# A two-layer graph network on one core: TensorE's gather table in 14 groups of 7 blocks, and another order of the second layer's supertile

**Profile.** One profiled execution on the slowest core, in us unless ns is written; L12 is line 12 of the kernel. 1 busy time (PEld: TensorE's weight loads), 2 busy tenths in 40 slices (PEclk: granted clock), 3 DMA queues, 4 the chain that ended last, 5 costly groups with the idle time before them and its releaser, 6 DMA issues.

```text
span 7218.7 us, 180305 instructions
## 1 busy us (share of the span) xinstructions
PE 6572.0 (91%) x51990; PEld 3516.5 (49%) x51990; DVE 5359.5 (74%) x12939; ACT 2896.0 (40%) x12716; POOL 5075.2 (70%) x5373
## 2 busy tenths in 40 slices
PE   5999999999999999978999999999999999999997
PEld 2555555555555555544444444444444444444444
DVE  5665566666556666557888888888888888888887
ACT  1222222222222222235555555555555555555555
POOL 5777777777777777766666666666666666666664
PEclk9999999999999999988999999999999999999998
DMA  3111111111111111112111111111111111111111
GB/s 88 26 27 26 26 26 26 26 26 26 26 26 26 26 26 26 27 16 48 32 32 32 32 31 32 32 32 32 33 31 32 32 32 32 32 32 31 32 32 28
DMA packets 352383, 224.29 MB, mean 31 GB/s; under 512 B 114250, under 2 KB 349338, under 8 KB 351721
## 3 DMA queue, kind: packets, MB, share of 16 engines
q0 software_dynamic: 170080, 87.42, 9.5%
q1 hardware_dynamic: 182274, 136.54, 7.3%
HBM read 218.43 MB, written 5.12 MB: 31 GB/s over the span
## 4 chain that ended last, share of the span: by engine, by line
DVE 33%; POOL 27%; issue 25%; DVEq 6%; PE 6%; POOLq 1%; ACT 1%; DMA 0%; SPq 0%; ACTq 0%
POOL z L410 27%; DVE prod L1066 7%; DVE prod L1062 5%; PE w_ps L623 5%; DVE squares L1090 5%; DVEq L905 4%; DVE t L1072 4%; DVE squares L1106 3%; DVE tail L1076 2%; DVE vsh L1050 2%; DVE acc L912 1%; DVE group_hot L1101 1%; DVE reduced_sb L1032 1%; DVE prod L1082 1%; DVE p L1057 1%
## 5 line engine op out<-in xcount | busy, mean ns | idle before, releaser
L410 POOL DMA_INDIRECT z<-h_table,idx x5315 | 5043.1, 949 | 2015.3 <-issue 1612.5
L623 PE MATMUL w_ps<-stage,prod 128*128 128x416 bf16 x15000 | 2747.4, 340 | 92.7 <-DVE prod L920 86.1
L623 PEld LDWEIGHTS w_ps<-stage,prod 128*128 128x128 bf16 x15000 | 1416.6, 98 | 1197.6 <-issue 100.7
L488 ACT ACTIVATE z<-z,squares 128x32 f32<-128x32 f32 x3125 | 735.5, 309 | 2332.0 <-DMA z<-h_table,idx 2177.3
L757 PE MATMUL hp_ps<-stage,squares 128*128 128x416 bf16 x7440 | 1418.1, 341 | 124.1 <-DVE squares L1106 109.5
L539 ACT ACTIVATE hid<-w_ps,b_sb 128x320 f32<-128x320 f32 x625 | 329.6, 527 | 1877.2 <-PE w_ps L693 1877.2
L912 DVE TENSOR_TENSOR acc<-acc,w_ps 32x32 f32 x1250 | 213.2, 171 | 1143.6 <-PE w_ps L633 1103.7
L757 PEld LDWEIGHTS hp_ps<-stage,squares 128*128 128x128 bf16 x7440 | 677.2, 98 | 736.6 <-DVE squares L1106 181.3
L920 DVE TENSOR_TENSOR prod<-sc_ps,feat 128x1024 bf16<-128x1024 f32 x625 | 765.3, 1225 | 39.7 <-issue 33.0
L546 ACT ACTIVATE coef<-z,ft_sh_sb 128x32 f32<-128x32 f32 x3125 | 722.8, 309 | 0.0
L566 ACT ACTIVATE near<-iota_sb,rel_sb 128x32 f32<-128x32 f32 x3125 | 722.6, 309 | 0.0
(11 more groups left out here) (89 smaller groups left out, 5583.2 us busy)
## 6 DMA issues: line engine op xcount, KB each, us to landing
z<-h_table,idx POOLq DMA_INDIRECT x5315
feat<-key_table SPq DMA_DIRECT2D x311, 192.0 KB
ft_sh_sb<-in_ft_sh SPq DMA_DIRECT2D x625, 90.0 KB, 1.9
h_table<-big SPq DMA_DIRECT2D x10, 312.5 KB
x_sb<-in_x SPq DMA_DIRECT2D x1, 1562.5 KB
prod<-in_dst_flat SPq DMA_DIRECT2D x1, 1562.5 KB
rel_sb<-in_dst_t SPq DMA_DIRECT2D x1, 1562.5 KB, 35.3
out<-x_sb SPq DMA_DIRECT2D x5, 312.5 KB
```

The costliest lines, as they stand in the source:

```text
L410: pool.indirect_dma_start(z[:, r, u, :], None, rows, bass.IndirectOffsetOnAxis(ap=idx[:, r, u:u + 1], axis=0)).then_inc(z_in[r], 16)
L488: last = nc.scalar.activation(z[:, r, u, :], z[:, r, u, :], ACT.Copy, scale=ew_all[:, bass.ds(n * G + u, 1)])
L623: mm = pe.matmul(fold_ps[:, k, 0:NC * D], pick[k][:, blk, :], parts[:, t, :, blk, :], start=(blk == 0 and t == 0), stop=(blk == GB - 1 and ...
```

**Timings so far.**

| what | value |
|---|---|
| time, median of 3 runs | 7220.58 us (7219.08 to 7220.83) |
| profiled execution, time | 7220.74 us |
| its span | 7218.7 us |
| granted TensorE clock, mean | 0.989 |
| TensorE matmuls busy | 6572.0 us (91%) |
| VectorE busy | 5359.5 us (74%) |
| GpSimd busy | 5075.2 us (70%) |
| ScalarE busy | 2896.0 us (40%) |

**Reference program.**

```python
h = jnp.maximum(_layernorm(x), 0.0)                  # x: 12500 x 32; 400000 edges, sorted by dst
x = x + segment_sum(h[src] * edge_weight[:, None], dst, 12500)
h = jnp.maximum(_layernorm(x), 0.0)
x = x + L1(h, ...)

def L1(node_attr, edge_index, edge_sh, edge_feat, W1, b1, W2, b2, si_w0, si_w1):
    w = (relu(edge_feat @ W1 + b1) @ W2 + b2).reshape(e, 4, 8, 8)
    w_000, w_011, w_101, w_110 = (w[:, 0], w[:, 1], w[:, 2], w[:, 3])
    s, v = node_attr[:, :8], node_attr[:, 8:].reshape(n, 8, 3)
    s_e, v_e = s[src], v[src]
    sh0, sh1 = edge_sh[:, 0], edge_sh[:, 1:4]
    m0 = 0.25 * (einsum('ei,eio->eo', s_e * sh0[:, None], w_000)
                 + C110 * einsum('eim,em,eio->eo', v_e, sh1, w_110))
    m1 = 0.25 * (einsum('ei,em,eio->eom', s_e, sh1, w_011)
                 + einsum('eim,eio->eom', v_e * sh0[:, None, None], w_101))
    out0 = segment_sum(m0, dst, n) + SI_SCALE * (s @ si_w0)
    out1 = segment_sum(m1, dst, n) + SI_SCALE * einsum('nim,io->nom', v, si_w1)
    return concatenate([out0, out1.reshape(n, 24)], -1)
```

**Change tried.** The table is cut into 14 groups of 7 blocks (448 columns for each matmul in place of 416, 21 matmuls for a gathered tile in place of 24). The group numbers of all edges that TensorE gathers are computed once at the start into `group_of`, by a shift, a multiplication and a shift, and no longer by one shift in each supertile. In the second layer `prod` has 43 columns in place of 40: the three columns that come from `w_011` are written beside the others and no longer added onto them; ScalarE copies their sums to `tail_sums`, and TensorE folds them with a second matmul. On VectorE the load of the column into a register moves behind the first product, the selection of the group ahead of it, and its last reduction to the end; on TensorE the half of a gather moves ahead of `hidden`; on ScalarE the scaling of the rows moves ahead of the relu. The waits for the gathered rows move from VectorE to ScalarE, behind whose `scalars_ready` VectorE now starts.

```diff
+ROW = PC + 3
...
-GB = 8
+GB = 7
...
+            def edge_rows(b, r, s):
                 n = b * R1 + r
+                bv, v = before(b, r, R1, 1)
+
+                def scale():
+                    act.wait_ge(z1_in[v], arrivals(bv, v))
+                    act.wait_ge(ft_in[v], (bv + 1) * 16)
+                    if s is None or s >= 3:
+                        act.wait_ge(wts_used, n - 2)
+
+                    def row_selected():
+                        if on_pe(v) and (s is None or s > R1):
+                            act.wait_ge(selected1, nth(bv, v) + 1)
+                    scale_rows(n - 1, v, v % 2, row_selected)
+                    if s is None or s - 1 + R1 < S:
+                        copy_indices(n - 1 + R1, v, idx1_ready)
+
+                def copy_tail():
+                    act.wait_ge(sum1_reduced, n - 3)
+                    nc.scalar.activation(tail_sums[:, r % 2, :, 1:4], sums_i[:, :, PC:ROW], ACT.Copy
+                                         ).then_inc(tail_copied, 1)
+
+                if s is None or 1 <= s <= S:
+                    scale()
+                if s is None or s >= 4:
+                    copy_tail()
...
             def fold_sums(k, q):
-                return pe.matmul(total1_ps[q], reduced_sb[:, k].rearrange("p o c -> p (o c)"), stacked_sb[:],
-                                 start=True, stop=True)
+                pe.matmul(total1_ps[q], reduced_sb[:, k].rearrange("p o c -> p (o c)"), stacked_sb[:],
+                          start=True, stop=False)
+                return pe.matmul(total1_ps[q], tail_sums[:, k].rearrange("p o c -> p (o c)"), stacked_sb[:],
+                                 start=False, stop=True)
...
-                if s is None or 2 <= s <= S + 1:
-                    pe.wait_ge(wts_used, n - 1)
-                elif s >= S + 2:
-                    pe.wait_ge(acc1_done, n - 5)
-                if s is None or s < S:
-                    pe.wait_ge(ft_in[r], (b + 1) * 16)
-                    hidden(r, q).then_inc(hidpre_ready, 1)
...
                 gathers_half = s is None or R1 <= s + (2 if on_pe(r) else 3) < S
                 if gathers_half and s != 3:
                     half_gather()
+                if s is None or 2 <= s <= S + 1:
+                    pe.wait_ge(wts_used, n - 1)
+                elif s >= S + 2:
+                    pe.wait_ge(acc1_done, n - 5)
+                if s is None or s < S:
+                    pe.wait_ge(ft_in[r], (b + 1) * 16)
+                    hidden(r, q).then_inc(hidpre_ready, 1)
...
+            def group_number(to, of, steps, first):
+
+                groups_i = to.bitcast(I32)
+                nc.vector.tensor_scalar(groups_i, of, block_bits, None, ALU.logical_shift_right).then_inc(steps, 1)
+                dve.wait_ge(steps, first + 1)
+                nc.vector.tensor_scalar(groups_i, groups_i, DIV_BY, None, ALU.mult).then_inc(steps, 1)
+                dve.wait_ge(steps, first + 2)
+                nc.vector.tensor_scalar(groups_i, groups_i, DIV_BITS, None, ALU.logical_shift_right).then_inc(steps, 1)
+                dve.wait_ge(steps, first + 3)
+            dve.wait_ge(part_in, 32)
+            group_number(key_group, key_part, key_cut, 0)
+            nc.vector.scalar_tensor_tensor(key_low, key_group, -float(GB * P), key_part, ALU.mult, ALU.add).then_inc(key_cut, 1)
+            group_number(group_of[:], group_of[:].bitcast(I32), groups_cut, 0)
+            nc.vector.tensor_copy(group_of[:], group_of[:].bitcast(I32)).then_inc(groups_cut, 1)
...
             def select_group(n, b, r):
 
                 k = r % PEG
-                done = n * 3
-                dve.wait_ge(idx0_ready[r], b + 1)
-                nc.vector.tensor_scalar(group_id[:], idx[:, r, GT:G], (GB * P).bit_length() - 1, None,
-                                        ALU.logical_shift_right).then_inc(group_step, 1)
-                dve.wait_ge(group_step, done + 1)
-                nc.vector.tensor_tensor(group_hot[:], iota_ps[:, 0:NC], group_id[:].to_broadcast([P, NC]),
+                done = n * 2
+                nc.vector.tensor_tensor(group_hot[:], iota_ps[:, 0:NC], group_of[:, bass.ds(n, 1)].to_broadcast([P, NC]),
                                         ALU.is_equal).then_inc(group_step, 1)
                 dve.wait_ge(picked, n + 1)
-                dve.wait_ge(group_step, done + 2)
+                dve.wait_ge(group_step, done + 1)
...
-            def products(n, r, q, v, ready, take, gathered, reduce):
+            def products(n, r, q, v, ready, take, picks, select, reduce):
 
                 def step(i):
                     dve.wait_ge(prod_step, n * STEPS + i)
@@ -1047,39 +1078,35 @@
                 z_g = z[:, r].rearrange("p g (i c) -> p g i c", c=4)
                 sh1 = sh_sb[:, r, :, 1:4]
 
+                dve.wait_ge(scalars_ready, n + 1)
                 nc.vector.tensor_tensor(vsh[:], z_g[:, :, :, 1:4], sh1.unsqueeze(2).to_broadcast([P, G, MUL, 3]),
                                         ALU.mult).then_inc(prod_step, 1)
                 step(1)
                 nc.vector.tensor_reduce(cf[:, :, 0], vsh[:].rearrange("p g i m -> p (g i) m"), AX, ALU.add
                                         ).then_inc(prod_step, 1)
-                dve.wait_ge(scalars_ready, n + 1)
                 dve.wait_ge(wts_ready, ready)
                 nc.vector.tensor_tensor(p011[:], wts[:, :, 2 * MUL:3 * MUL].rearrange("p (g o) i -> p g o i", g=G),
                                         scalars[:, q].unsqueeze(2).to_broadcast([P, G, MUL, MUL]), ALU.mult
                                         ).then_inc(prod_step, 1)
-                take()
+                select()
                 dve.wait_ge(coef_ready, n + 1)
                 nc.vector.tensor_tensor(pr[:, :, 2 * MUL:PC].rearrange("p e (m o) -> p e m o", m=3),
                                         wts[:, :, 3 * MUL:4 * MUL].unsqueeze(2).to_broadcast([P, G * MUL, 3, MUL]),
                                         cf[:, :, 2:5].unsqueeze(3).to_broadcast([P, G * MUL, 3, MUL]), ALU.mult)
+                take()
+                picks()
                 step(2)
                 nc.vector.tensor_tensor(pr[:, :, 0:2 * MUL].rearrange("p e (b o) -> p e b o", b=2),
                                         wts[:, :, 0:2 * MUL].rearrange("p e (b o) -> p e b o", b=2),
                                         cf[:, :, 0:2].unsqueeze(3).to_broadcast([P, G * MUL, 2, MUL]), ALU.mult
                                         ).then_inc(wts_used, 1)
-                gathered()
                 step(3)
                 nc.vector.tensor_reduce(t011[:], p011[:], AX, ALU.add
                                         ).then_inc(prod_step, 1)
                 reduce()
                 step(4)
-                nc.vector.tensor_tensor(tail[:].rearrange("p g (m o) -> p g m o", m=3),
-                                        t011[:].unsqueeze(2).to_broadcast([P, G, 3, MUL]),
-                                        sh1.unsqueeze(3).to_broadcast([P, G, 3, MUL]), ALU.mult).then_inc(prod_step, 1)
-                step(5)
-                dve.wait_ge(wts_used, n + 1)
-                first_rows = prod[:, v, :, 0, 2 * MUL:PC]
-                nc.vector.tensor_tensor(first_rows, first_rows, tail[:], ALU.add).then_inc(msg1_ready, 1)
+                nc.vector.tensor_tensor(prod[:, v, :, :, PC:ROW], t011[:].unsqueeze(3).to_broadcast([P, G, MUL, 3]),
+                                        sh1.unsqueeze(2).to_broadcast([P, G, MUL, 3]), ALU.mult).then_inc(msg1_ready, 1)
...
             def select_group1(b, r):
 
-                i, v, done = nth(b, r, 3), (r + 3) % R1, nth(b, r, 3) * 3
-                dve.wait_ge(idx1_ready[v], b + (r + 3) // R1 + 1)
-                nc.vector.tensor_scalar(group1_id[:], idx[:, v, GT:G], (GB * P).bit_length() - 1, None,
-                                        ALU.logical_shift_right).then_inc(group1_step, 1)
-                dve.wait_ge(group1_step, done + 1)
-                nc.vector.tensor_tensor(group1_hot[:], iota_sb[:, 0:NC], group1_id[:].to_broadcast([P, NC]),
+                i, v, done = nth(b, r, 3), (r + 3) % R1, nth(b, r, 3) * 2
+                nc.vector.tensor_tensor(group1_hot[:], iota_sb[:, 0:NC], group_of[:, bass.ds(b * R1 + r + 3, 1)].to_broadcast([P, NC]),
                                         ALU.is_equal).then_inc(group1_step, 1)
                 dve.wait_ge(picked1, i + 1)
-                dve.wait_ge(group1_step, done + 2)
+                dve.wait_ge(group1_step, done + 1)
                 by_group = picked_ps.rearrange("p (c d) -> p d c", d=D)
                 nc.vector.tensor_tensor(group1_prod, by_group, group1_hot[:].unsqueeze(1).to_broadcast([P, D, NC]), ALU.mult
                                         ).then_inc(group1_step, 1)
-                dve.wait_ge(group1_step, done + 3)
+
+            def sum_groups1(b, r):
+
+                i, v = nth(b, r, 3), (r + 3) % R1
+                dve.wait_ge(group1_step, i * 2 + 2)
```

(102 more changed lines are left out.)

**Estimate beforehand.** It took gathers to bound the first layer and VectorE the second, then gathers at 5.62 us a supertile (375 us less). With some lost, 310 us less and some 4 us more at the start gave 6910 us, 6845 to 7000.

**After the run.**

| what | before | after |
|---|---|---|
| time, median of 8 runs each | 7219.72 us (7218.52 to 7220.83) | 6855.06 us (6850.43 to 6857.13) |
| span of the profiled execution | 7218.7 us | 6852.7 us |
| granted TensorE clock, mean | 0.989 | 0.989 |
| VectorE busy | 5359.5 us | 4949.4 us |
| GpSimd busy | 5075.2 us | 5072.2 us |

A forecast was written before the change was run, and what follows sets the result against it.

The forecast's parts named there:

- Gathers set the pace of the first layer, so fewer matmul steps count for nothing there: First layer: four gathers make 4.99 us a supertile, so three fewer matmul steps on TensorE were counted as no gain.
- VectorE is the limit of the second layer: Second layer: VectorE, busy 262 of 300 us, with its gaps sets 6.22 us a supertile; the change removes 0.95 us.
- The floor is 5.62 us a supertile, 375 us less: Second layer: once VectorE is down to about 5.3 us, 4.5 gathers of 1.25 us bind at 5.62 us, 375 us less.
- Some of it is lost to TensorE and to the earlier selection, about 5.7 us a supertile, so 310 us: Second layer: TensorE and the group selection's earlier wait leave about 5.7 us a supertile, 310 us less in all.
- near 5.4 us: Second layer: TensorE's busy time a supertile as the prediction put it, a reason to expect some gain lost.
- The early selection waits for the gather's matmuls: Second layer: waiting for most of 12 matmuls, 2 us every second supertile; with the load uncovered, about 7575 us; slower 0.04.
- The register load costs 0.52 us ahead of each vsh (the first product of a supertile) and a later product can cover it: Second layer, VectorE: 0.52 us of issue before each vsh, where the load sits, can be covered by the 1.14 us product.

**Why the prediction was right, and where it was too careful.**

The main cause: in the second layer VectorE set the pace, 6.22 us a supertile (5 tiles of 128 edges, of which GpSimd gathers 4.5 on average). The change takes work and a gap for a register load away from VectorE, so that it can do a supertile in less than the 5.62 us that GpSimd needs for its 4.5 gathers, one in 1.25 us, and the second layer falls to exactly the gathers' pace. Between the first gather of the second layer and the end, 3952.9 us became 3582.5 us; the start lost 4.4 us; the time went from 7219.7 to 6855.1 us.

The steps of the prediction, in short words:

- "Gathers set the pace of the first layer, so fewer matmul steps count for nothing there": right. 241 gathers in 300 us before and after, one in 1.25 us, while TensorE's busy time fell from 289 to 274 us. From the first gather to the second layer's first gather the two kernels differ by less than 1 us (55.02 to 3265.77 and 59.92 to 3270.21 us).
- "VectorE is the limit of the second layer": right. With the register load and the addition behind it moved on VectorE, and nothing else changed, the kernel before took 6930.2 us, 289 us less. With a gather left out of every second supertile it took 7219.35 us, no less; the changed kernel with the same gather left out took 6776.6 us, 78 us less. The limit changed hands.
- "The floor is 5.62 us a supertile, 375 us less": right, and it was reached: 240 gathers in 300 us, 370 us less in the second layer.
- "Some of it is lost to TensorE and to the earlier selection, about 5.7 us a supertile, so 310 us": this term was too large, and it is why the forecast of 6910 us lay 55 us above the result. It was a guess that no row priced, and TensorE's "near 5.4 us" in it is a slip: 271 of 300 us busy is 5.62 us of 6.22. With 7 blocks TensorE is busy 294 of 300 us and limits only at about 5.50 us a supertile, just below the gathers.
- "The early selection waits for the gather's matmuls": it does so for only 0.3 us in 2400 us of the changed kernel, but there VectorE has already waited for the gathered rows at the head of every second supertile, 29.0 us of 300 in 27 waits. With one gather less that wait is gone, and VectorE waits 31.4 us of 300 at the selection, 28 times. With the new order on 8 blocks TensorE is busy 300 of 300 us and VectorE waits up to 1.4 us there; the kernel still took 6857.0 us.
- "The register load costs 0.52 us ahead of each vsh (the first product of a supertile) and a later product can cover it": right in kind. The row read for it was a small one: in one round of the loop of six supertiles the gap was 0.52 to 0.63 us five times and 1.16 us once, and the mean is 0.65 us (406.3 us ahead of 625 vsh). With the load moved the gap is 0.07 us, VectorE waits 0.13 us a supertile for ScalarE's coefficients in its place, and 0.46 us a supertile is what the kernel before gained. What was missed is that the load's place is only one way to hide it: with the load put back at the head of the supertile the changed kernel took 6851.8 us. There the tail's addition, which waited for the instruction just ahead of it, is gone, and the load runs on the sequencer while the engine still works off what is queued.
- The parts do not add up. The load's move alone gives 289 us, the table of 7 blocks with the group numbers computed once gives 65 us (7157.0 us), the change without the 7 blocks 363 us (6857.0 us), and the whole 365 us. Beside the new order the 7 blocks are worth 2 us; they buy TensorE 6 us of slack in 300.

The 0.95 us for which GpSimd is busy with a gather were not taken apart by any run. The Trainium skill, "DMA: Bandwidth & Descriptors", section "SWDGE vs HWDGE vs iDMA", says that a DMA issued from GpSimd has its descriptors computed there by software, one pair for each DMA operation, before a DMA engine moves anything. The trace shows only that the DMA engines are far from full: their mean share is 0.19 while GpSimd's gathers follow each other without a pause.

What stays open: which of the other edits (the tail's own columns, the sums copied by ScalarE, TensorE's half gather ahead of `hidden`, ScalarE's scaling ahead of the relu) makes up the 75 us between the load's move alone and the floor. They were not tried one by one. One candidate shows in the trace: with the load moved alone VectorE waits 54.0 us in 2400 for ScalarE's coefficients, 0.13 us a supertile, and in the changed kernel this wait is gone. Nor was the tail's addition taken out alone, so that it is this wait that let VectorE run empty ahead of the load is read from the order of the rows and not shown by a run. And on 8 blocks, where TensorE never pauses and the gathers go at their full pace, no run shows which of the two would yield.

**What to carry to other kernels.**

Find the pace of the next engine before pricing a relief: here 1.25 us times 4.5 gathers named the gain to 10 us (375 against 365 us), and a table worth 65 us alone was worth 2 us beside the edits that had reached that floor. Leave the resource that is next in line one piece of work less, before and after, and it shows whether it is the limit: no change before, 78 us after. A wait that is absent may only be hidden behind another: with one gather less, the wait at the selection came up. A register load cost nothing here where its engine still had queued work; look for a semaphore wait just ahead of it that may let the engine run dry.

**What the runs showed of the hardware.**

The register load on VectorE's sequencer takes 0.30 us (300 to 319 ns in 386 loads of the kernel before), and 0.19 us of register operations follow. It runs beside the engine's instructions: in the kernel with the load at the head of the supertile and the new order, it began at 5500.6 us under a reduction and cost no gap, while before it stood in a gap of 0.52 us or more. The Trainium skill, "DMA: Bandwidth & Descriptors", section "Latency and other measured facts", gives a floor of about 600 ns for `tensor_load`. The load itself took half of that here; from its start to the end of the register operations it is 0.53 us (5001.71 to 5002.24 us).

A gather of 128 rows takes GpSimd 1.25 us, 0.95 us busy and 0.30 us between two, in both layers and in both kernels wherever GpSimd waits for nothing else.

TensorE busy in all of a 300 us window does not say what relief is worth: with 8 blocks in the new order it was, and the kernel took 6857.0 us; with 7 blocks it was busy 294 us, and the kernel took 6855.1 us.
